# Routed experts of a two-layer decoder: order of ScalarE's and VectorE's work in a step, GpSimd's loop written out, one tile fewer

**Profile.** The page is one execution under the profiler, slowest core; times in us unless marked ns, Lnnn a source line. Parts: engine busy times, 40 slices in busy tenths (PEclk is TensorE's granted clock), DMA queues, the critical chain, the costliest instruction groups (busy, mean ns, idle before and its releaser), DMA issues. The chain is left out here.

```text
span 2738.3 us, 41536 instructions
## 1 busy us (share of the span) xinstructions
PE 2212.9 (81%) x12096; PEld 1566.9 (57%) x12096; DVE 1751.6 (64%) x3169; ACT 1226.8 (45%) x1730; POOL 1206.9 (44%) x1152
## 2 busy tenths in 40 slices
PE   6678999956899649699997946699794959599979
PEld 5523333335556327588886935355373736488878
DVE  6458888826566474288885759566336665377755
ACT  2326777732433212288783224255431212388851
POOL 1235433332234346199994102122236134488862
PEclk9859999978899869899998979599897979799999
DMA  5552222137677352334335433444245142466555
GB/s 167 172 195 95 66 65 63 56 96 247 167 175 181 95 199 30 107 131 157 118 100 181 167 138 95 115 110 109 80 166 184 56 174 45 130 204 196 184 172 187
DMA packets 262184, 368.02 MB, mean 134 GB/s; under 512 B 61624, under 2 KB 142808, under 8 KB 258216
## 3 DMA queue, kind: packets, MB, share of 16 engines
q1 hardware_dynamic: 184232, 263.03, 30.8%
q0 software_dynamic: 35584, 82.46, 10.2%
q10 hardware_dynamic: 42240, 20.98, 2.6%
HBM read 365.03 MB, written 118.17 MB: 176 GB/s over the span
## 5 line engine op out<-in xcount | busy, mean ns | idle before, releaser
L1058 DVE TENSOR_REDUCE attn_neg_max<-attn_s_ps 128x1 f32<-128x512 f32 x512 | 323.0, 684 | 85.9 <-PE attn_s_ps L1002 85.7
L965 ACT ACTIVATE attn_probs<-attn_st_ps 128x1024 f32<-128x1024 f32 x256 | 254.4, 1024 | 147.4 <-PE attn_st_ps L983 146.3
L1002 PE MATMUL attn_s_ps<-attn_k_st,attn_q_st 48*128 48x512 f32 x512 | 207.1, 485 | 55.0 <-DMA attn_k_st<-kT_parts 33.7
L1002 PEld LDWEIGHTS attn_s_ps<-attn_k_st,attn_q_st 48*128 48x128 f32 x512 | 91.7, 198 | 223.7 <-DVE attn_neg_max L1058 175.4
L2994 DVE TENSOR_TENSOR ffn0experts_up_lo<-ffn0experts_up_raw,ffn0experts_up_hi 128x1408 fp32r<-128x1408 f32 x80 | 189.7, 2372 | 40.9 <-ACT ffn0experts_up_hi L2890 40.9
L2883 POOL TENSOR_TENSOR ffn0experts_dn_lo<-ffn0experts_dn_raw,ffn0experts_dn_hi 128x1536 fp32r<-128x1536 f32 x40 | 186.8, 4670 | 19.2 <-ACT ffn0experts_dn_hi L2923 17.3
L2994 DVE TENSOR_TENSOR ffn1experts_up_lo<-ffn1experts_up_raw,ffn1experts_up_hi 128x1024 fp32r<-128x1024 f32 x96 | 143.1, 1491 | 48.4 <-ACT ffn1experts_up_hi L2890 48.4
L1545 DVE CUSTOM_DVE_ANT_0 attn_masked<-attn_s_ps,attn_mask 128x512 f32<-128x512 f32 (+3 forms) x256 | 120.9, 490 | 80.4 <-PE attn_s_ps L1483 78.2
L432 POOL TENSOR_TENSOR qkv_q_cos<-qkv_qkv,qkv_cos 128x640 f32<-128x640 f32 x32 | 53.9, 1686 | 246.5 <-ACT qkv_qkv L378 246.5
L983 PE MATMUL attn_st_ps<-attn_q_st,attn_k_st 50*128 50x512 f32 x512 | 160.3, 458 | 2.1 <-DMA attn_q_st<-attn_max_lo 1.1
L2883 POOL TENSOR_TENSOR ffn1experts_dn_lo<-ffn1experts_dn_raw,ffn1experts_dn_hi 128x1024 fp32r<-128x1024 f32 x48 | 136.9, 2851 | 37.5 <-ACT ffn1experts_dn_hi L2923 37.5
(11 more groups left out here) (578 smaller groups left out, 6895.2 us busy)
## 6 DMA issues: line engine op xcount, KB each, us to landing
ffn0experts_up_raw<-in_w_up SPq DMA_DIRECT2D x40, 1408.0 KB
ffn1experts_up_raw<-in_w_up SPq DMA_DIRECT2D x48, 1024.0 KB
ffn0experts_dn_raw<-in_w_down SPq DMA_DIRECT2D x40, 768.0 KB
ffn1experts_dn_raw<-in_w_down SPq DMA_DIRECT2D x48, 512.0 KB
qT_parts<-qkv_qT_hi ACTq DMA_DIRECT2D x48, 256.0 KB
attn_q_st<-qT_parts SPq DMA_DIRECT2D x128, 96.0 KB
attn_q_st<-qT_parts SPq DMA_DIRECT2D x48, 256.0 KB, 3.7
ffn_y<-ffn1experts_y SPq DMA_DIRECT2D x48, 256.0 KB, 3.1
```

The costliest lines, as they stand in the source:

```text
L965: act.activation(probs[g][:, :, :], st_ps[g % 2][:, :, :], ACT.Exp, scale=scale).then_inc(exp_ready, 1)
L1002: pe.matmul(s1_ps[BANK[g]][:, :], q_st[p][half, hp, qt * P:(qt + 1) * P], k_st[p][half, :], start=True, stop=True).then_inc(s1_ready, 1)
L1058: dve.tensor_reduce(neg_max[p % 2][:, col:col + 1], s1_ps[BANK[g]][:, :], AX.X, ALU.max, negate=True).then_inc(s1_read, 1)
```

**Timings so far.**

| what | value |
|---|---|
| median of 3 runs | 2746.02 us (2740.64 to 2747.05) |
| the profiled execution | 2739.86 us, span 2738.3 us |
| layer 0, copies of the expert output `y`: 40, first and last start | 1168.4 and 1453.6 us |
| layer 1, copies of the expert output `y`: 48, first and last start | 2387.5 and 2643.5 us |
| layer 0, start of the gate products of two tiles in succession | 1302.50 and 1309.92 us |
| layer 1, the same | 2504.01 and 2509.42 us, the second after 0.22 us of waiting |
| busy in 1170 to 1440 us (270 us) | PE 253.32, DVE 229.91, ACT 215.91, POOL 259.65 us |
| busy in 2385 to 2640 us (255 us) | PE 240.52, DVE 196.40, ACT 214.76, POOL 220.70 us |
| granted TensorE clock in both stretches | 1.00 |

**Reference program.**

```python
combine = jnp.einsum('nk,nke->ne', topk_scores, jax.nn.one_hot(topk_idx, N_EXPERTS, dtype=scores.dtype))
out = jnp.zeros_like(flat)
for e in range(N_EXPERTS):
    h = jax.nn.silu(flat @ Wu[e]) * (flat @ Wg[e])
    out = out + combine[:, e:e + 1] * (h @ Wd[e])
```

**Change tried.** Four things change in `expert_phase`, for both layers. ScalarE rounds the first half of the next tile's up and gate weights first in a step, then copies the output of the tile whose down product was made in the step before (stage 6 in place of the end of stage 5), then rounds the transposed hidden values. VectorE subtracts for the first half of the next weights first, and for the transposed hidden values after that. GpSimd's steps are written out in place of the loop, and a one-element addition on it (`spare`) ahead of each gather is dropped. The number of tiles is 39 and 47 in place of 40 and 48, and the output scratch is one tile shorter.

```diff
-    U, UC, NTL, NE = m.units, m.chunks, m.tiles, m.routed
+    U, UC, NE = m.units, m.chunks, m.routed
+    NTL = 2 * T // P + NE - 1
+    HALF = m.tiles // 2
...
                 sp.dma_start(y_out[bass.ds(tile_of(st, 6) * P, P), :], y[p][:, :]).then_inc(stored[p], 16)
             pipeline(sp, NTL, DEPTH, step, 4)
             for p in range(2):
-                sp.wait_ge(stored[p], 16 * (NTL // 2))
+                sp.wait_ge(stored[p], 16 * ((NTL + 1 - p) // 2))
...
         def _(pool):
-            pool.memset(spare[:, :], 0.0).then_inc(spare_step, 1)
-            pool.wait_ge(spare_step, 1)
...
-                    pool.wait_ge(spare_step, t + 1)
-
-                    pool.tensor_tensor(spare[:, 1:2], spare[:, 0:1], spare[:, 0:1], ALU.add).then_inc(spare_step, 1)
                     pool.indirect_dma_start(x[p][:, :], None, xn_dram, bass.IndirectOffsetOnAxis(ap=idx[p][:, 0:1], axis=0)).then_inc(gathered[p], 16)
...
-            pipeline(pool, NTL, DEPTH, step, 4)
+            unrolled(pool, NTL, DEPTH, step, 4)
...
         def _(act):
...
             def step(st):
+                if st.live(3):
+                    t, p = st.item(3), st.slot(3, 2)
+                    act.wait_ge(up_in[p], 16 * st.uses(3, 2))
+                    if st.reused(3, 2):
+                        act.wait_ge(up_ready, t - 1)
+                    split_half(0, up_hi[p], up_raw[p])
+                if st.live(6):
+                    t, p = st.item(6), st.slot(6, 2)
+                    act.wait_ge(down_ready, t + 1)
+                    if st.reused(6, 2):
+                        act.wait_ge(stored[p], 16 * (st.uses(6, 2) - 1))
+                    act.activation(y[p][:, :], y_ps[p][:, :], ACT.Copy).then_inc(y_ready, 1)
                 if st.live(5):
                     t, p = st.item(5), st.slot(5, 2)
                     act.wait_ge(h_ps_ready, t + 1)
                     if st.reused(5, 2):
                         act.wait_ge(down_ready, t - 1)
                     act.activation(hT_hi[p][:, :, :], h_ps[:, :, :], ACT.Copy).then_inc(hT_hi_ready, 1)
-                if st.live(3):
-                    t, p = st.item(3), st.slot(3, 2)
-                    act.wait_ge(up_in[p], 16 * st.uses(3, 2))
-                    if st.reused(3, 2):
-                        act.wait_ge(up_ready, t - 1)
-                    split_half(0, up_hi[p], up_raw[p])
...
-                if st.live(5):
-                    t, p = st.item(5), st.slot(5, 2)
-                    act.wait_ge(down_ready, t + 1)
-                    if st.reused(5, 2):
-                        act.wait_ge(stored[p], 16 * (st.uses(5, 2) - 1))
-                    act.activation(y[p][:, :], y_ps[p][:, :], ACT.Copy).then_inc(y_ready, 1)
...
         def _(dve):
...
             def step(st):
+                if st.live(3):
+                    t, p = st.item(3), st.slot(3, 2)
+                    if st.reused(3, 2):
+                        dve.wait_ge(up_ready, t - 1)
+                    split_half(0, t, up_lo[p], up_raw[p], up_hi[p])
                 if st.live(5):
                     t, p = st.item(5), st.slot(5, 2)
                     dve.wait_ge(hT_hi_ready, t + 1)
                     if st.reused(5, 2):
                         dve.wait_ge(down_ready, t - 1)
                     dve.tensor_tensor(hT_lo[p][:, :, :], h_ps[:, :, :], hT_hi[p][:, :, :].bitcast(F32), ALU.subtract).then_inc(hT_lo_ready, 1)
-                if st.live(3):
-                    t, p = st.item(3), st.slot(3, 2)
-                    if st.reused(3, 2):
-                        dve.wait_ge(up_ready, t - 1)
-                    split_half(0, t, up_lo[p], up_raw[p], up_hi[p])
...
-    y = scratch("y", [m.slots, D])
+    y = scratch("y", [m.slots - P, D])
```

More of the change, by code:

```diff
@@ L2771, in expert_phase @@
         ident = sb("ident", [P, P])
-        plan = sb("plan", [1, NTL, 2], I32)
+        plan = sb("plan", [1, m.tiles, 2], I32)
         idx = [sb(f"idx{p}", [P, 1], I32) for p in range(4)]
@@ L2787, in expert_phase @@
         y = [sb(f"y{p}", [P, D]) for p in range(2)]
-        spare = sb("spare", [P, 2])
         x_ps = ps("x_ps", [P, KD, P])
@@ L2796, in expert_phase @@
         pads_set = sem("pads_set")
-        spare_step = sem("spare_step")
         idx_in = [sem(f"idx_in{p}") for p in range(4)]
@@ L2832, in tile_of @@
             def tile_of(st, stage):
-                return st.item(stage) // 2 + st.slot(stage, 2) * (NTL // 2)
+                return st.item(stage) // 2 + st.slot(stage, 2) * HALF
             def step(st):
```

**Outcome.** Change in run time: +3.6%.

The changed kernel takes 2841.17 us (median, 2834.99 to 2844.9) beside 2743.33 us for the kernel before (2737.42 to 2747.05). The ratio is 1.0356, 95% interval 1.0328 to 1.0385: 98 us slower. Three lines of the page of after: its span, the busy times, and the granted TensorE clock in 40 slices of the span.

A forecast was written before the change was run, and what follows sets the result against it. The prediction took the alternation of VectorE's `up_lo` and GpSimd's `dn_lo` to bound a step. Layer 0 adds 39 x 0.7 - 7.3 = 20 us, layer 1 47 x 0.35 - 5.4 = 11: 31 more, 2777 us, between 2706 and 2800.

The forecast's parts named there:

- `hT_lo` on the path: VectorE: `hT_lo`, free under `dn_lo` before, now stands behind `up_lo`: 0.5 us more a step in layer 0, 0.35 in layer 1.
- the step that failed: Layer 0: `dn_lo` may now and then get in ahead of the second `up_lo`, put at another 0.2 us a step.
- the two don't run together: VectorE's `up_lo` and GpSimd's `dn_lo` alternate: 3.36 us of `dn_lo` and 1.49 of `up_lo` in a layer 0 step.
- `dn_lo` takes its turn ahead of the first `up_lo`: GpSimd and VectorE: `dn_hi` is still rounded before `up_hi`, so `dn_lo` goes first and `up_lo` waits as before.
- dropping GpSimd's one-element addition saves nothing: GpSimd's spare addition: dropping it saves nothing, as its 1.57 us are time in which `up_lo` runs.
- the two dropped tiles give back 12.7 us: One tile fewer in each layer: gives back 7.3 us in layer 0 and 5.4 us in layer 1.
- The way to the other side: VectorE's first `up_lo` precedes `dn_lo`; TensorE bounds steps at 6.95 and 5.19 us: 2708 us; chance of faster 0.27.

**Why the prediction was wrong.**

The changed kernel was measured at 2841 us, 98 us slower than before. The prediction had said 2777 us, 31 us slower: the direction was right, and the time is 41 us above its upper bound of 2800. The one reason that it priced well, `hT_lo` on the path, is a small part of the loss. With the 0.46 and 0.33 us a step that the traces show for it, and two tiles fewer, the kernel would be some 21 us slower (39 x 0.46 + 47 x 0.33 - 12.7, an estimate). The rest is the step that failed.

**The main cause.** VectorE's `up_lo` (raw weights less their rounded part) and GpSimd's `dn_lo` (the same for the down weights) don't run at the same time; each waits for the other to end. `hT_lo` is VectorE's subtraction for the transposed hidden values; `up_lo` comes twice a step, once for each half of the weights. The change put VectorE's `hT_lo` behind an `up_lo` that waits for `dn_lo`, and made VectorE late for its second `up_lo`. In layer 0 that let `dn_lo` start 0.23 us ahead of that `up_lo` in every second step (7.9 and 12.6 us in turn, where all took 7.42), which made TensorE wait 3.0 us and then run at a granted clock of 0.50. With VectorE's order alone put back the kernel took 2730 us; with the order kept, and one wait added that holds `dn_lo` until that `up_lo` has ended, 2749 us, with the clock at 1.00 throughout the stretch of layer 0 that was read.

**That the two don't run together** was read rightly from the trace. In the changed kernel `dn_lo` takes 3.48 us where it starts first and 4.69 where it doesn't, `up_lo` 1.6 against 4.7 us. The Trainium skill says this of it ("SBUF — State Buffer", section "SBUF: two separate sides"): the shared pair of ports is "an exclusive lock, not a bandwidth split", and a VectorE operation with two SBUF inputs and a GpSimd operation that reads SBUF hold it for a whole instruction. The numbers here agree, and so does its remark that the order of issue decides who is held up ("Who interferes with whom").

**That `dn_lo` takes its turn ahead of the first `up_lo`,** though `up_hi` is now ready earlier, was right. In the changed kernel the two `up_lo` in succession took 6.46 us with `dn_lo` between them.

**That `hT_lo` then stands on the path, 0.5 us a step in layer 0 and 0.35 in layer 1,** was right. In layer 0 a short step of the changed kernel takes 7.88 us in place of 7.42, and TensorE waits 0.78 us for `hT_lo` in it. Layer 1's regular step went from 5.40 to 5.73 us, and back to 5.40 with VectorE's order alone put back; for the whole layer 11 us were forecast and 6.4 measured, as a tile went from 5.45 to 5.70 us on average. In the kernel with `dn_lo` held, the steps of layer 0 in which `dn_lo` still goes first take 8.19 us beside the 8.0 expected (7.42 and the 0.56 of `hT_lo`).

**The step that failed** is the forecast's term for `dn_lo` starting too early: "In layer 0 `dn_lo` may now and then get in ahead of the second `up_lo`, which I put at another 0.2 us a step". It was named but priced as a rarity. It happens in every second step of layer 0, and two steps take 20.5 us where before they took 14.8, 5.7 us more, or 2.8 a step. Some 0.5 of that is `hT_lo`, so the term put at 0.2 us a step was 2.3. Of the 5.7 us, 3.0 are the early `dn_lo` and the place of `hT_lo` with the clock up (7.89 + 9.9 us in the kernel with GpSimd's loop and addition put back), and 2.7 are the clock: the gate and up products took 7.1 in place of 4.37 us. The forecast had no term for the clock. Over the 19 pairs of steps between the first and the last output copy 5.7 us are 108 us; less the dropped tile's 7.4 that is 101 us, and layer 0 was measured 98.5 us longer. TensorE's two levels, 1.2 and 2.4 GHz, are as the Trainium skill has them ("TensorE: Matmul & The Clock Gate", section "What's actually happening"). The trace shows both: with waits of 0.47 us a step before the change the granted clock stayed at 1.00, and after one of 3.0 us it was 0.50. Not after each such wait: with GpSimd's loop and addition put back it stayed at 1.00 after five of them.

The early start was there to be read in the trace of before, by argument at least: `dn_lo` started 0.25 us after the second `up_lo` (1301.09 and 1300.84), and the change moves that `up_lo` back by some 0.5 us, while what releases `dn_lo` comes from ScalarE and does not move with it. A margin of 0.25 us against a shift of 0.5 says "often", not "now and then". The trace of after bears it out. Counted from the start of the gate products, the second `up_lo` went from 5.75 us (1302.50 to 1308.25) to 6.21 us (1321.51 to 1327.72), while `dn_lo` went from 6.07 us (1308.57) to 5.98 us (1327.49). The step after a flip is spared, as VectorE waits 3.46 us for ScalarE in it and so isn't late for its next second `up_lo`.

**That dropping GpSimd's one-element addition saves nothing** was right: with it and GpSimd's loop put back the kernel took 2852 us, no better, and with both orders put back a step takes as long without the addition as it did with it (7.41 and 5.40 us). **That the two dropped tiles give back 12.7 us** was right: with the orders of ScalarE and VectorE both put back, and the tiles still dropped, the kernel took 2729 us, 0.9943 of before, or 16 us (9 to 22) less.

**The way to the other side,** VectorE's two `up_lo` in succession with `dn_lo` behind, was to bring a step down to TensorE's own work of 6.95 us (7.42 less its wait of 0.47). It did not occur in the steps read of the changed kernel. It did in some steps of the kernel with `dn_lo` held, and they take 6.74 us by the starts of `h`. That is less than TensorE's own work, since the `h` at the beginning of such a step was late itself, behind a step of 8.19 us: it did not wait for TensorE, and the `h` at the end did, for 0.64 us. No two such steps stand in succession in layer 0, so whether they would hold 6.95 us isn't shown; what is shown is that the change doesn't bring them about.

**What to carry to other kernels.**

Where two engines exclude each other, write down the start times of both instructions and how much each side's start moves with the change; if the shift is larger than the margin, the order flips, and a flip is priced with the whole length of the other's instruction. An operation that runs hidden under another engine's turn is free there and is not free one place later. A wait that grows from 0.5 to 3 us on TensorE can bring slower products after it, here 2.7 us more, as much again as the early start itself.

**What the runs showed of the hardware.**

- With `dn_lo` waiting while an `up_lo` ran and the next `up_lo` right behind it, `dn_lo` went next (6.46 us for the pair). Where `dn_lo` was released by a semaphore at the end of the first `up_lo`, the next `up_lo` went first (3.14 us for the pair). Who waited already had the turn.
- GpSimd's issue of the gather took 2.18 us where it began while `up_lo` was running (1324.96 to 1327.14, the `up_lo` ending at 1326.3) and 0.96 to 0.97 us where it began just ahead of one or after it. In the kernel before, the one-element addition stood ahead of it and took 1.57 us in the same place. So what was dropped as work came back as waiting.
- With GpSimd's loop and addition put back, some long steps kept the clock at 1.00 and others in the same trace didn't, with the same order of work and the same wait of 3.0 us on TensorE. Over each of its 19 long steps and 3 us behind it, the mean granted clock goes with the length: 1.00 in the five that took 9.9 us, 0.88 in the four of 11.5, and 0.77 or 0.78 in the ten of 12.1 to 12.7. What decides which of them lose it stays open.
